# Expert numbers eight at a time, loads ahead of stores, and edge sums kept by relation, in a graph layer with experts

## The chip, the cores and the metric

The kernel runs on one core of a Trainium2 chip. Its time is the device time in microseconds: the median of three runs before the change is 3825.74 us (3823.04 to 3826.25).

## The reference

One layer works on 3125 nodes with 256 features each, `x`. `xn` is `x` after a layer norm.

- A graph network of three layers on `xn`: for 103125 edges (source, destination, one of 8 relations) `agg[r, n]` is the sum of the sources' rows over the edges of relation `r` that end in node `n`; then `h = act(sum over r of agg[r] @ W[l, r] + h @ root[l] + bias[l])`, with ReLU in the first two layers and a sigmoid in the third. The edges come sorted by destination.
- Linear attention on `xn`: `q, k, v` from one matrix, a softmax of `k` over the nodes, `context = k^T v` for each of 4 heads, `q @ context @ W_out + b_out`. Both results are added to `x`.
- Experts: after another layer norm each node goes to 2 of 8 experts by a router (softmax, the two largest, weights normalized). An expert is a layer norm with its own gain and bias, `gelu(. @ W1[e] + b1[e]) @ W2[e] + b2[e]`, with 256 inner to 1024 hidden and back. The two outputs, weighted, are added to `x`.

Everything is float32.

## The kernel before

Nodes are handled in 25 tiles of 128 (`NT`). Instructions of each engine are written out by hand in its own block, and engines meet through counting semaphores.

**Edges.** The edges are 806 tiles of 128 (`ETILES`). For each tile GpSimd (POOL) gathers the 128 source rows from a DRAM copy of `h` (line 463), into a ring of 22 places (`gath`); VectorE makes a one-hot matrix for eleven tiles at once (line 930) that says, for each edge, to which of 16 neighbouring nodes and 8 relations it belongs (`WN` x `REL` = `WC` = 128 columns; the 16 nodes begin at the tile's window). TensorE multiplies rows by one-hot (line 1261) into one of three banks, and VectorE adds the 128 x 2 x 128 result into `agg`, at the window (line 959). `agg` is a ring over 256 nodes, in which a node's 8 relations lie side by side, so a tile's add is two runs of 128. Window offsets come into VectorE's registers by one load for eleven tiles (line 945).

**Nodes.** The tiles are cut into 25 spans of 33 (the last has 14), and span `m` finishes node tile `m - 1`. At tile 8 of a span (`READY`) the sums of that node tile are complete: `whole` folds the ring's overlap back and raises `node_ready`. Then ScalarE copies `h` (line 553) and the sums, re-ordered so that relations lie apart, into `aggst` (line 561, two copies), and VectorE zeroes the ring's half at tile 14 (`ZERO`, line 913), as soon as the copies are done. TensorE computes the node tile in six pieces at tiles 12 to 17 (`PIECES`; tiles 10 to 13 in the last span): bias and `h @ root` (lines 1197, 1199), then 16 products with the relations' matrices (line 1204). ScalarE applies the activation (line 594 or 607), SP stores the rows for the next layer's gathers (line 363). The last node tile (24) is computed after the last span by `whole_node`. The next layer's gathers wait for all rows. The three layers differ in what rides along: preparation of q, k, v in layer 0, attention in layer 1, the residual, norms and router in layer 2. A flag computed at the start chooses a slow general path if an edge tile does not fit its window or the ring; with these edges it isn't taken.

**Experts.** After routing, the node rows are scattered into 56 slots of 128 rows (`SLOT_T`), each for one expert, its number in `slot_exp`. For slot `s`, SP loads the rows (`xs`, line 410) and the expert's first matrix (line 396) and stores the result (line 414), all in one queue (`feed`). TensorE turns the rows (line 1141, `turn_rows`), VectorE scales them (line 1089), TensorE computes the hidden layer (line 1362, `hidden`), ScalarE the GELU (line 731), TensorE the second layer with all experts' matrices resident (line 1373, `outer`), and VectorE adds the bias (line 1101). TensorE's order is: hidden layer of `s + 1`, turn of `s + 2`, second layer of `s`; in `outer` it first loads the expert's number (line 1368). POOL finally gathers the results of both choices (line 508).

Of the kernel before, what the change touches and what calls it, by code (L numbers as in the profile page):

```python
# [12 lines left out]
P = 128  # L13
# [24 lines left out]

WN = 16
WC = WN * REL  # L40
RING = 2 * P
RC = RING * REL
# [3 lines left out]
READY, ZERO = 8, 14  # L46
# [28 lines left out]
SLOT_T += SLOT_T % 2  # L75
# [10 lines left out]
def gps_layer(nc, x, src, dst, etype, gw, groots, gbias, wqkv, wout, bout,  # L86
              Wr, br, ln_g, ln_b, W1, b1, W2, b2, out):
    ctx = ExitStack()
    with ctx:
# [55 lines left out]
        hT = carve(D)  # L145
# [11 lines left out]
        e_loc = carve(EC * P).rearrange("p (c n) -> p c n", c=EC)  # L157
        e_win = carve(EC)
        e_win8 = carve(EC)
# [75 lines left out]
        NODE_BANK, TURN_BANK, ROUTER_BANK = 3, 4, 5  # L235
# [80 lines left out]
        def gathered(l, slot, turn):  # L316
            return (fills(slot) * l + turn + 1) * 16

# [10 lines left out]
        def _(sp):  # L329
# [182 lines left out]
        def _(act):  # L512
# [33 lines left out]
            def h_stage(l, t):  # L546
# [5 lines left out]
                wait_apart(act, "node_mm", NT * l + t)  # L552
                nc.scalar.copy(hT, tile_of(hT_all, t)).then_inc(S["h_staged"], 1)

            def stage_in(l, t, at):

                h_stage(l, t)
                for k in range(KD):
# [565 lines left out]
        def _(pe):  # L1124
# [65 lines left out]
            def node_piece(l, t, p):  # L1190
# [227 lines left out]
```

## Time and profile before

| | |
|---|---|
| median of 3 runs | 3825.74 us |
| the profiled execution: time / span | 3831.95 / 3830.1 us |
| TensorE (PE) matmul busy | 2966.7 us, 77% |
| GpSimd (POOL) busy | 2393.0 us, 62% |
| VectorE (DVE) busy | 1754.3 us, 46% |
| ScalarE (ACT) busy | 685.0 us, 18% |
| granted TensorE clock, mean | 0.839 |
| instructions | 57998 |

A busy share is a mean over stages that have different limits. The three graph layers fill the time from about 60 to 3185 us, routing follows, the experts run from about 3280 to 3754 us, and the results are gathered until the end. Times in the rows below are microseconds from the span's start, and a mean of one instruction is in nanoseconds.

### The profile page before, as it was taken

The page shows a single profiled execution, that of the slowest core. Times are in us where ns is not written, and L with a number is a line of the kernel's source. Part 1 is how long each engine was busy: PE and PEld are TensorE (multiplying, and loading weights), DVE is VectorE, ACT ScalarE, POOL GpSimd, SP SyncE. Part 2 cuts the span into 40 slices and gives each one's busy share as a digit, 9 for nine tenths or more (in the row PEclk, how much of TensorE's full clock was granted, in tenths as well). Part 3 has the DMA queues.
Part 4 walks back from the last instruction along what each step waited for, and adds up shares of the span by engine and source line. Part 5 has one row for each costly group of instructions (what it writes and reads, how often), then busy time and mean ns, then how long its engine had stood idle before and what let it go on. Part 6 is the DMA issues. An engine that isn't in the chain of part 4 may idle for free.

```text
span 3830.1 us, 57998 instructions
## 1 busy us (share of the span) xinstructions
PE 2966.7 (77%) x16126; PEld 2552.1 (67%) x16127; DVE 1754.3 (46%) x3667; ACT 685.0 (18%) x1322; POOL 2393.0 (62%) x2536
## 2 busy tenths in 40 slices
PE   2878888888868888988888687787777782799991
PEld 2767677777657777777777576676666661688881
DVE  5555554555545554454454355555555552111112
ACT  0111111111111111111111122222222121222220
POOL 3777777777757777777777477777777763100005
PEclk9888888888988877787887787888888885899996
DMA  4333333333443333333333433333333333344443
GB/s 150 114 113 116 115 113 113 117 113 113 118 122 108 109 107 108 107 109 108 108 110 107 129 106 105 105 106 105 106 105 105 105 98 136 132 152 153 159 151 120
DMA packets 210905, 447.61 MB, mean 117 GB/s; under 512 B 59599, under 2 KB 115752, under 8 KB 210666
## 3 DMA queue, kind: packets, MB, share of 16 engines
q0 software_dynamic: 120864, 330.20, 29.4%
q1 hardware_dynamic: 86544, 115.01, 8.9%
q10 hardware_dynamic: 3386, 1.24, 0.1%
q14 instruction: 81, 0.66, 0.1%
q8 instruction: 30, 0.49, 0.1%
HBM read 411.22 MB, written 35.05 MB: 117 GB/s over the span
## 4 chain that ended last, share of the span: by engine, by line
POOL 45%; PE 25%; issue 21%; DMA 3%; DVE 2%; DVEq 1%; ACT 1%; SPq 1%; ACTq 1%; POOLq 0%
POOL arena L463 42%; PE bank L1261 8%; PE bank L1373 5%; PE bank L1362 5%; PE bank L1204 4%; DMA arena<-rows_dram,arena 2%; POOL xs_dram L497 1%; POOL arena L508 1%; DVEq L945 1%; PE bank L1199 1%; PE bank L1197 1%; DVE arena L959 0%; PE bank L1141 0%; ACT arena L561 0%; ACT hT_all L731 0%
## 5 line engine op out<-in xcount | busy, mean ns | idle before, releaser
L463 POOL DMA_INDIRECT arena<-rows_dram,arena x2418 | 2289.5, 947 | 854.0 <-issue 782.3
L1261 PE MATMUL bank<-arena 128*128 128x128 f32 x9672 | 1769.8, 331 | 573.8 <-DVE arena L959 296.2
L1261 PEld LDWEIGHTS bank<-arena 128*128 128x128 f32 x9672 | 1539.9, 231 | 817.0 <-DVE arena L959 421.5
L959 DVE TENSOR_TENSOR arena<-arena,bank 128x256 f32 x2418 | 1019.0, 421 | 1383.5 <-PE bank L1261 1062.2
L1204 PE MATMUL bank<-arena 128*128 128x256 f32 x2400 | 610.6, 396 | 0.0
L1204 PEld LDWEIGHTS bank<-arena 128*128 128x128 f32 x2400 | 456.0, 203 | 52.8 <-issue 0.9
L561 ACT COPY arena<-arena 128x1024 f32<-128x1024 f32 x150 | 301.2, 2056 | 611.8 <-DVE arena L905 314.9
L930 DVE TENSOR_TENSOR arena<-bank,arena 128x1408 f32<-128x1408 f32 x222 | 355.8, 1604 | 40.5 <-DMA arena<-in_L_ffn_br_dram 24.9
L508 POOL DMA_INDIRECT arena<-ys_dram,pos x50 | 48.3, 966 | 498.0 <-DMA ys_dram<-arena 483.1
L1373 PE MATMUL bank<-arena,hT_all 128*128 x896 | 207.6, 385 | 37.0 <-issue 21.0
L1362 PEld LDWEIGHTS bank<-arena 128*128 128x128 f32 x1792 | 209.7, 193 | 3.9 <-DMA arena<-in_L_ffn_W_dram 1.2
L1373 PEld LDWEIGHTS bank<-arena,hT_all 128*128 128x128 f32 x896 | 165.4, 189 | 69.9 <-issue 49.3
L1362 PE MATMUL bank<-arena 128*128 128x128 f32 x1792 | 210.6, 276 | 0.0
L731 ACT ACTIVATE hT_all<-bank,arena 128x128 f32<-128x128 f32 x448 | 127.9, 369 | 335.8 <-PE bank L1362 335.6
L544 ACT COPY arena<-arena 128x11 int32 (+1 forms) x222 | 44.4, 201 | 739.5 <-PE bank L1261 722.4
L1141 PE MATMUL bank<-ident,arena 128*128 128x128 f32 x312 | 73.9, 325 | 123.6 <-DMA arena<-xs_dram 78.2
L1089 DVE TENSOR_SCALAR arena<-bank,arena 128x128 f32<-128x128 f32 x112 | 40.8, 406 | 279.7 <-PE bank L1141 279.7
L913 DVE MEMSET arena<- 128x2048 f32 x75 | 132.4, 1765 | 41.7 <-issue 25.9
L1141 PEld LDWEIGHTS bank<-ident,arena 128*128 128x128 f32 x312 | 37.9, 158 | 143.6 <-issue 131.0
L594 ACT ACTIVATE arena<-bank 128x256 f32<-128x256 f32 x50 | 19.3, 385 | 601.6 <-PE bank L1204 601.6
L1199 PE MATMUL bank<-arena 128*128 128x256 f32 x300 | 122.8, 550 | 0.0
L1101 DVE TENSOR_TENSOR arena<-bank,arena 128x256 f32<-128x256 f32 x56 | 23.8, 425 | 199.1 <-PE bank L1373 199.1
(173 smaller groups left out, 867.2 us busy)
## 6 DMA issues: line engine op xcount, KB each, us to landing
arena<-in_L_ffn_W_dram SPq DMA_DIRECT2D x112, 512.0 KB, 3.9
arena<-rows_dram,arena POOLq DMA_INDIRECT x2418, 2.7
arena<-in_L_ffn_W_dram SPq DMA_DIRECT2D x8, 1024.0 KB
arena<-xs_dram SPq DMA_DIRECT2D x56, 128.0 KB, 2.1
ys_dram<-arena SPq DMA_DIRECT2D x56, 128.0 KB, 1.7
rows_dram<-arena SPq DMA_DIRECT2D x50, 128.0 KB
xs_dram<-zrow SPq DMA_DIRECT2D x25, 256.0 KB, 3.1
arena<-in_L_gnn_weights_dram SPq DMA_DIRECT2D x6, 1024.0 KB, 9.1
```

The source lines that it names most:

```text
L463: nc.gpsimd.indirect_dma_start(out=gath[:, slot, :], out_offset=None, in_=rows_dram[l], in_offset=bass.IndirectOffsetOnAxis(ap=idx_ring[:, ...
L561: nc.scalar.copy(aggst[:, k, :, :], agg[:, k, at:at + TC].rearrange("p (n r) -> p r n", r=REL)).then_inc(S["stage_full"], 1)
L731: m = nc.scalar.activation(hTq[c][:, h * HC // 2 + q, :], bank[1 + 2 * c + h][:, q * P:(q + 1) * P], ACT.Gelu, bias=b1c[:, bass.ds(e, 1), ...
L913: nc.vector.memset(agg[:, :, at:at + TC], 0.0).then_inc(S["agg_zero"], 1)
L930: nc.vector.tensor_tensor(onehot[:, CH * half:CH * half + n, :], bank[IOTA_BANK][:, 0:WC].unsqueeze(1).to_broadcast([P, n, WC]), loc[:, ba ...
L959: nc.vector.tensor_tensor(acc, acc, bank[EDGE_BANKS[u % 3]][:, 0:KD * WC].rearrange("p (k n) -> p k n", k=KD), ALU.add).then_inc(S["tile_a ...
L1141: m = nc.tensor.transpose(bank[b][:, k * P:(k + 1) * P], rows[:, k * P:(k + 1) * P], ident[:, :])
L1199: nc.tensor.matmul(o, hT[:, k * P:(k + 1) * P], wroot[:, k, :], start=False, stop=False)
L1204: m = nc.tensor.matmul(o, aggst[:, k, r, :], wrel[:, k, r * D:(r + 1) * D], start=False, stop=c == CALLS - 1)
L1261: mm = nc.tensor.matmul(bank[EDGE_BANKS[u % 3]][:, k * WC:(k + 1) * WC], gath[:, slot, k * P:(k + 1) * P], onehot[:, slot, :], start=True, ...
L1362: m = nc.tensor.matmul(o, w1s[c][:, k, q * P:(q + 1) * P], xsT[c][:, k, :], start=k == 0, stop=k == KD - 1)
L1373: m = nc.tensor.matmul(bank[5 + c][:, 0:D], hTq[c][:, q, :], w2q[q][:, bass.ds(e * D, D)], start=q == 0, stop=q == HC - 1)
```

## The change

- TensorE's block in the expert stage handles eight slots in one round of its loop instead of two. The eight experts' numbers come into registers by one load at the head of the round, in place of one load in each `outer`.
- In SP's queue the store of slot `s - 1` is issued behind the loads of rows and weights for slot `s + 2`. Before, the store of slot `s` came directly after them, and so ahead of the loads of the next slot.
- `agg` is laid out by relation: `[k, relation, node]` with 256 + 16 nodes, in place of `[k, node x relation]`. A tile's add is then 2 x 8 runs of 16. The one-hot column of an edge is `16 * relation + node`. TensorE reads the sums for a node's 16 products directly from the ring, and the copies into `aggst` are gone. `h` has two staging places by the node tile's parity, the last node's results get their own bank, the pieces run at tiles 9 to 14 (9 to 13 in the last span), and the zeroing is at tile 17 and waits for the node's products instead of the copies.

The diff, without the general path, the carving of memory and repeated renames:

```diff
-READY, ZERO = 8, 14
+READY, ZERO = 8, 17
-STAGE, POST, TURN, BACK = READY, 19, 23, 26
-PIECES = {12: (0,), 13: (1,), 14: (2,), 15: (3,), 16: (4,), 17: (5,)}
-LAST_PIECES = {10: (0,), 11: (1, 2), 12: (3, 4), 13: (5,)}
+STAGE, LAST_STAGE, POST, TURN, BACK = 4, 11, 19, 23, 26
+PIECES = {9: (0,), 10: (1,), 11: (2,), 12: (3,), 13: (4,), 14: (5,)}
+LAST_PIECES = {9: (0, 1), 10: (2,), 11: (3,), 12: (4,), 13: (5,)}
...
-SLOT_T += SLOT_T % 2
+SLOT_T += -SLOT_T % 8
...
-        agg_w = carve(KD * (RC + WC))
-        agg = agg_w.rearrange("p (k n) -> p k n", k=KD)
-        aggst_w = carve(KD * REL * P)
-        aggst = aggst_w.rearrange("p (k r n) -> p k r n", k=KD, r=REL)
+        agg_w = carve(KD * REL * RN)
+        agg = agg_w.rearrange("p (k r n) -> p k r n", k=KD, r=REL)
...
-            def feed(i, more):
+            def store_rows(s, c):
+                sp.wait_ge(S["out_back"], s + 1)
+                sp.dma_start(slot_rows(ys_dram[0:SLOTS, :], s), orow[c]).then_inc(s_ys[c], 16)
+
+            def feed(i, c, first, last):
+                s = 2 * i + c
+                if not last:
+                    sp.wait_ge(S["xs_turned"], s + 1)
+                    sp.dma_start(xs[c], slot_rows(xs_dram, s + 2)).then_inc(s_xs[c], 16)
+                    sp.wait_ge(S["hid_mm"], 2 * s + 2)
+                    load_weights(s + 2, c)
+                if not first:
+                    store_rows(s - 1, 1 - c)
+
+            for c in range(2):
+                feed(0, c, c == 0, False)
+            with sp.Fori(1, SLOT_T // 2 - 1) as i:
                 for c in range(2):
-                    s = 2 * i + c
-                    if more:
-                        sp.wait_ge(S["xs_turned"], s + 1)
-                        sp.dma_start(xs[c], slot_rows(xs_dram, s + 2)).then_inc(s_xs[c], 16)
-                        sp.wait_ge(S["hid_mm"], 2 * s + 2)
-                        load_weights(s + 2, c)
-                    sp.wait_ge(S["out_back"], s + 1)
-                    sp.dma_start(slot_rows(ys_dram[0:SLOTS, :], s), orow[c]).then_inc(s_ys[c], 16)
-
-            feed(0, True)
-            with sp.Fori(1, SLOT_T // 2 - 1) as i:
-                feed(i, True)
-            feed(SLOT_T // 2 - 1, False)
+                    feed(i, c, False, False)
+            for c in range(2):
+                feed(SLOT_T // 2 - 1, c, False, True)
+            store_rows(SLOT_T - 1, 1)
...
-            def stage_in(l, t, at):
-
-                h_stage(l, t)
-                for k in range(KD):
-                    wait(act, "node_ready", NT * l + t + 1)
-                    wait_apart(act, "node_mm", NT * l + t)
-                    nc.scalar.copy(aggst[:, k, :, :], agg[:, k, at:at + TC].rearrange("p (n r) -> p r n", r=REL)).then_inc(S["stage_full"], 1)
+                wait_apart(act, "node_mm", NT * l + t - is_int(t, NT - 1))
+                nc.scalar.copy(hT[place_of(t, par) // P], tile_of(hT_all, t)).then_inc(S["h_staged"], 1)
...
-                                    stage_in(l, t, 0 if s.par else TC)
+                                    h_stage(l, t, s.par)
+                                if is_last(s) and u == LAST_STAGE:
+                                    h_stage(l, NT - 1, 0)
...
-                    stage_in(l, NT - 1, 0)
...
-            nc.vector.tensor_scalar(e_wini, e_wini, REL.bit_length() - 1, None, ALU.logical_shift_left).then_inc(S["edges_made"], 1)
-            link(nc.vector.tensor_scalar(e_win8, e_win, float(REL), None, ALU.mult))
-            nc.vector.tensor_tensor(e_loc, e_code, e_win8.unsqueeze(2).to_broadcast([P, EC, P]), ALU.subtract).then_inc(S["edges_made"], 1)
+            link(nc.vector.tensor_tensor(e_off, e_dstf, e_win.unsqueeze(2).to_broadcast([P, EC, P]), ALU.subtract))
+            nc.vector.scalar_tensor_tensor(out=e_loc, in0=e_typ, scalar=float(WN), in1=e_off, op0=ALU.mult, op1=ALU.add).then_inc(S["edges_made"], 1)
...
             def clean(l, t, at):
 
-                wait(dve, "stage_full", KD * (NT * l + t + 1))
-                nc.vector.memset(agg[:, :, at:at + TC], 0.0).then_inc(S["agg_zero"], 1)
+                wait(dve, "node_mm", NT * l + t + 1)
+                nc.vector.memset(agg[:, :, :, at:at + P], 0.0).then_inc(S["agg_zero"], 1)
...
-                                acc = agg[:, :, bass.ds(wins[j], WC)]
-                                nc.vector.tensor_tensor(acc, acc, bank[EDGE_BANKS[u % 3]][:, 0:KD * WC].rearrange("p (k n) -> p k n", k=KD),
+                                acc = agg[:, :, :, bass.ds(wins[j], WN)]
+                                nc.vector.tensor_tensor(acc, acc, bank[EDGE_BANKS[u % 3]][:, 0:KD * WC].rearrange("p (k r n) -> p k r n", k=KD, r=REL),
                                                         ALU.add).then_inc(S["tile_add"], 1)
...
+                    if is_int(t, NT - 1):
+                        pe.wait_ge(S["qkv_out"], NT)
+                        wait(pe, "mctx_out", min(l, 1))
...
-                    if r == 0:
+                    if r == 0 and general:
                         wait_apart(pe, "stage_full", KD * n + k + 1)
-                    m = nc.tensor.matmul(o, aggst[:, k, r, :], wrel[:, k, r * D:(r + 1) * D], start=False, stop=c == CALLS - 1)
+                    elif c == 0:
+                        wait_apart(pe, "node_ready", n + 1)
+                    m = nc.tensor.matmul(o, agg[:, k, r, at:at + P], wrel[:, k, r * D:(r + 1) * D], start=False, stop=c == CALLS - 1)
...
-            def outer(s, c):
-
-                e = pe.value_load(slot_exp[0:1, bass.ds(s, 1)], min_val=0, max_val=EXP - 1)
+            def outer(s, c, e):
+
...
-            def slot(i, more):
-                for c in range(2):
-                    s = 2 * i + c
-                    if more or c == 0:
-                        hidden(s + 1, 1 - c, i + 1 + c)
-                    if more:
-                        turn_rows(s + 2, c, i + 2)
-                    outer(s, c)
+            def slots(i, last):
+
+
+                _, experts = nc.values_load_multi_w_load_instructions(
+                    slot_exp[0:1, bass.ds(8 * i, 8)], engines=(pe.engine,), min_val=0, max_val=EXP - 1,
+                    skip_runtime_bounds_check_because="clamped when they were made")
+                for j in range(8):
+                    s, c = 8 * i + j, j % 2
+                    if not (last and j == 7):
+                        hidden(s + 1, 1 - c, 4 * i + (j + 1) // 2 + 1)
+                    if not (last and j >= 6):
+                        turn_rows(s + 2, c, 4 * i + (j + 2) // 2 + 1)
+                    outer(s, c, experts[j])
...
-            slot(0, True)
-            with pe.Fori(1, SLOT_T // 2 - 1) as i:
-                slot(i, True)
-            slot(SLOT_T // 2 - 1, False)
+            slots(0, False)
+            with pe.Fori(1, SLOT_T // 8 - 1) as i:
+                slots(i, False)
+            slots(SLOT_T // 8 - 1, True)
```

## Rows read from the trace of the kernel before

**Rows 1.** Chain that ended last, by line (share of the span).

```profile
POOL arena L463 42%; PE bank L1261 8%; PE bank L1373 5%; PE bank L1362 5%; PE bank L1204 4%; DMA arena<-rows_dram,arena 2%; POOL xs_dram L497 1%; POOL arena L508 1%; DVEq L945 1%; PE bank L1199 1%; PE bank L1197 1%; DVE arena L959 0%; PE bank L1141 0%; ACT arena L561 0%; ACT hT_all L731 0%
```

**Rows 2.** Busy us by stage: PE, PEld, DVE, ACT, POOL; clock; DMA share, GB/s.

```profile
60.70:1070.00 1009.30, 821.52 (x4485) 706.69 (x4486) 516.78 (x986) 159.84 (x312) 763.52 (x806) 0.86 0.39 116
...
3288.00:3747.00 459.00, 416.45 (x2705) 371.57 (x2705) 62.32 (x162) 123.67 (x433) 0.00 (x0) 1.00 0.43 153
```

**Rows 3.** Waits, whole run: engine, line, waited for: us, times, longest.

```profile
POOL arena L463 <- ACT arena L544: 71.8, 46, 53.4
```

**Rows 4.** Timeline of TensorE, slot 0: start, us, instruction, count, [idle before].

```profile
3288.03 0.38 PE L1141 MATMUL bank<-ident,arena 128*128 128x128 f32 x2
3288.25 3.62 PE L1373 MATMUL bank<-arena,hT_all 128*128 x16
3291.71 3.73 PE L1362 MATMUL bank<-arena 128*128 128x128 f32 x32
3295.28 0.38 PE L1141 MATMUL bank<-ident,arena 128*128 128x128 f32 x2
```

**Rows 5.** Timeline of TensorE, the last slots.

```profile
3730.93 3.72 PE L1373 MATMUL bank<-arena,hT_all 128*128 x16 [0.72 <-ACT hT_all L731]
3734.48 3.73 PE L1362 MATMUL bank<-arena 128*128 128x128 f32 x32
3738.31 0.41 PE L1141 MATMUL bank<-ident,arena 128*128 128x128 f32 x2
3739.39 3.71 PE L1373 MATMUL bank<-arena,hT_all 128*128 x16 [0.67 <-issue]
...
3746.52 7.07 PE L1373 MATMUL bank<-arena,hT_all 128*128 x32
```

**Rows 6.** Chain of waits between two slots, in order: start, us, what.

```profile
3513.64 0.35 SPq L414
...
3514.19 2.20 DMA arena<-xs_dram
...
3516.93 0.68 issue
```

**Rows 7.** The same chain over the whole run: a load of eleven numbers.

```profile
2674.39 2.51 DVEq L945
```

**Rows 8.** Timeline of TensorE at the end of the first layer.

```profile
1068.51 0.71 PE L1261 MATMUL bank<-arena 128*128 128x128 f32 x4 [1.45 <-DMA arena<-rows_dram,arena]
...
1078.93 1.89 PE L1204 MATMUL bank<-arena 128*128 128x256 f32 x8
...
1082.81 0.67 PE L1197 MATMUL bank<-arena,ones 1*128 1x256 f32 x2 [0.91 <-ACT arena L553]
...
1084.75 8.56 PE L1204 MATMUL bank<-arena 128*128 128x256 f32 x32
```

**Rows 9.** The page's groups of VectorE: count | busy us, mean ns | idle before.

```profile
L959 DVE TENSOR_TENSOR arena<-arena,bank 128x256 f32 x2418 | 1019.0, 421 | 1383.5 <-PE bank L1261 1062.2
...
L913 DVE MEMSET arena<- 128x2048 f32 x75 | 132.4, 1765 | 41.7 <-issue 25.9
```

**Rows 10.** Timeline of VectorE, routing: two reads that are not contiguous.

```profile
3206.26 0.58 DVE L1068 TENSOR_TENSOR arena<-arena 128x200 f32<-128x200 f32 x1
...
3209.23 0.64 DVE L1076 TENSOR_TENSOR arena<-iota_w,arena 128x472 f32<-128x472 f32 x1
```

**Rows 11.** Busy time (as rows 2): a loop's round, and eleven tiles catching up.

```profile
500.00:582.50 82.50, 67.90 (x364) 58.30 (x363) 42.22 (x81) 13.42 (x26) 62.49 (x66) 0.83 0.39 114
...
2171.93:2181.59 9.66, 7.54 (x44) 6.93 (x44) 6.17 (x12) 0.20 (x1) 7.48 (x8) 0.82 0.37 108
```

**Rows 12.** Timeline of VectorE at the start.

```profile
25.54 0.17 DVE L762 TENSOR_SCALAR arena<-arena 128x7 int32<-128x7 int32 x1
...
25.82 1.09 DVE L764 TENSOR_TENSOR arena<-arena 128x896 f32<-128x896 f32 x1
```

**Rows 13.** DMA queues from 2300 to 3000 us: packets, MB, share.

```profile
q14 instruction: 41, 0.34, 0.2%
```

More of the change, by code:

```diff
@@ L41 @@
 RING = 2 * P
-RC = RING * REL
+RN = RING + WN
 TC = P * REL
-READY, ZERO = 8, 14
+READY, ZERO = 8, 17
 SPAN_INV = -(-(1 << 16) // SPAN)
@@ L144, in gps_layer @@
         xT = carve(D)
-        hT = carve(D)
+        hT = [carve(D) for _ in range(2)]
         bias_row = carve(LAYERS * D)
@@ L317, in gathered, with place_of, node_bank @@
             return (fills(slot) * l + turn + 1) * 16
+        def place_of(t, par):
+            return P * (t % 2 if isinstance(t, int) else 1 - par)
+        def node_bank(t):
+            return bank[LAST_BANK if is_int(t, NT - 1) else NODE_BANK]
         def tile_of(a, t):
@@ L704, in general @@
                                 b = bank[GEN_BANKS[k][h]][:, :].rearrange("p (n r) -> p r n", r=REL)
-                                m = nc.scalar.copy(aggst[:, k, :, h * P // 2:(h + 1) * P // 2], b)
+                                m = nc.scalar.copy(agg[:, k, :, h * P // 2:(h + 1) * P // 2], b)
                             m.then_inc(S["stage_full"], 1)
@@ L902, in whole @@
                     k = (PAIRS + 1) * l + (t - 1) // 2 + 1 if isinstance(t, int) else (PAIRS + 1) * l + odd[0] + 1
-                    nc.vector.tensor_tensor(agg[:, :, 0:WC], agg[:, :, 0:WC], agg[:, :, RC:RC + WC], ALU.add).then_inc(S["folded"], 1)
+                    nc.vector.tensor_tensor(agg[:, :, :, 0:WN], agg[:, :, :, 0:WN], agg[:, :, :, RING:RN], ALU.add).then_inc(S["folded"], 1)
                     wait(dve, "folded", k)
-                    nc.vector.memset(agg[:, :, RC:RC + WC], 0.0).then_inc(S["node_ready"], 1)
+                    nc.vector.memset(agg[:, :, :, RING:RN], 0.0).then_inc(S["node_ready"], 1)
                     wait(dve, "node_ready", NT * l + t + 1)
@@ L945, in span @@
                             _, wins = nc.values_load_multi_w_load_instructions(
-                                win_row[0:1, bass.ds(SPAN * s.m + CH * a, tiles)], engines=(dve.engine,), min_val=0, max_val=RC - REL,
+                                win_row[0:1, bass.ds(SPAN * s.m + CH * a, tiles)], engines=(dve.engine,), min_val=0, max_val=RING - 1,
                                 skip_runtime_bounds_check_because="masked when they were made")
@@ L1198, in node_piece @@
                     for k in range(KD):
-                        nc.tensor.matmul(o, hT[:, k * P:(k + 1) * P], wroot[:, k, :], start=False, stop=False)
+                        nc.tensor.matmul(o, hT[0 if general else place_of(t, par) // P][:, k * P:(k + 1) * P], wroot[:, k, :], start=False, stop=False)
                 for c in PIECE_CALLS[p]:
                     k, r = divmod(c, REL)
-                    if r == 0:
+                    if r == 0 and general:
                         wait_apart(pe, "stage_full", KD * n + k + 1)
-                    m = nc.tensor.matmul(o, aggst[:, k, r, :], wrel[:, k, r * D:(r + 1) * D], start=False, stop=c == CALLS - 1)
+                    elif c == 0:
+                        wait_apart(pe, "node_ready", n + 1)
+                    m = nc.tensor.matmul(o, agg[:, k, r, at:at + P], wrel[:, k, r * D:(r + 1) * D], start=False, stop=c == CALLS - 1)
                 if p == len(PIECE_CALLS) - 1:
@@ L1233, in after_node, with whole_node @@
                     router(t)
-            def whole_node(l, t):
+            def whole_node(l, t, general):
                 for p in range(len(PIECE_CALLS)):
-                    node_piece(l, t, p)
+                    node_piece(l, t, p, 0, general)
             pe.wait_ge(S["gb_in"], 16)
@@ L1285, in _ @@
                     after_node(l, NT - 2)
-                    whole_node(l, NT - 1)
+                    whole_node(l, NT - 1, False)
                     if l == 1:
```

31 lines of the change are left out of this document (15 added, 16 removed).

## The prediction

> **What bounds the kernel now.** I read three views in this order: the chain of work that ended last, busy time by stage, and then the order of instructions where a stage is not explained by its busiest engine. In the chain [rows 1] the reader sees POOL's line 463, the gathers of the edge rows, with 42% of the span; no other line comes to more than 8%. By stage [rows 2] the first layer is 1009.3 us for 806 gathers, 1.252 us each, and the other two layers look alike. POOL's wait for fresh indices [rows 3] is 71.8 us in all, of which 53.4 is the start-up: inside a layer POOL never stops, and every other engine has air (TensorE 821.5 us busy, VectorE 516.8 of the 1009.3). So whatever the change does between the first and the last gather of a layer is hidden behind POOL as long as TensorE and VectorE stay under 1.252 us a tile. Worth anything are the three layer ends, the start, and the expert stage, where POOL does nothing and TensorE is busy 416.5 of 459.0 us [rows 2].
>
> That last figure looks like a bound engine; the order of its instructions says otherwise. In steady state second-layer products of one slot begin 8.46 us after those of the slot before (3730.93 to 3739.39), and the turn (line 1141) begins 1.08 us ahead of them [rows 5]. In slot 0, whose rows were there early, the turn begins only 0.22 us ahead of them, the products run into the next slot's hidden layer after 3.46 us, and that into the next turn after 3.57 us [rows 4]. No gap is left there, although slot 0 loads its expert's number too. From 3288.25 to 3746.52 [rows 4, 5] lie 54 intervals, 458.3 us, 8.49 each; gapless ones would be 3.46 + 3.57 + 0.22 = 7.25. Rows 6 show what fills the rest. The store of a slot's result waits for that result (the store is issued at 3513.64); the next rows' load stands behind it in SP's queue and lands at 3516.39; only then does TensorE turn them, and then come 0.68 us of "issue" with nothing running, the load of the expert's number, which TensorE's queue reaches only once the rows have released it.
>
> **The change part by part.**
>
> *Loads ahead of the store.* Four transfers a slot as before, on the same SP queue; only the store moves behind the next slot's rows and weights. The rows of slot s+2 are then asked for one whole slot (over 7 us) before their turn, against a landing of 2.20 us [rows 6]. The store does not become late: the weights it now stands behind wait for hidden layer s, which TensorE finishes before the products of s-1 whose result is stored. So TensorE's queue meets no wait that is still open, and its instruction stream runs ahead of the array as in slot 0. Per interval the turn's 1.08 falls to 0.22, and 3730.93 to 3738.31 (7.38) falls to 7.03: together 8.46 to 7.25. What hides the loads: the 3.46 us of products queued ahead. If that cover fails, the rival below applies.
>
> *Eight numbers at once.* Eight loads become one of eight. VectorE's load of eleven takes 2.51 us [rows 7]; eight are 1.8 by proportion, an estimate. It stands between the products of one group and the hidden layer of the next, behind 3.46 us of queued products, so I cost it at nothing; uncovered it would be 7 x 1.8 = 13 us. With the first edit made, this one adds little: a load that the queue reaches early is already free in slot 0 [rows 4]. The two edits share one gap, and I do not add their gains.
>
> The bounds for the stage: 53 intervals with a turn fall to 7.25 at best, the 54th has no turn and takes 7.1 as before (3739.39 to 3746.52 [rows 5]); 458.3 - (53 x 7.25 + 7.1) = 67 us. At worst only the 0.68 goes, 36 us. I take 7.30 for small transitions (the products of rows 5 need 3.55 us to the hidden layer, 3730.93 to 3734.48, those of rows 4 only 3.46): 458.3 - 394.0 = 64 us saved, near the best end, since rows 4 are this very code without the late rows. After that POOL's gathers of results begin earlier by as much and are unchanged.
>
> *Sums kept by relation.* The 150 staging copies of ScalarE go, with their wait. Inside a layer that is hidden. At a layer's end: the node's pieces start one tile earlier, which fills the 1.45 us in which TensorE waited for the last gathers (before 1068.51); the last node's copy of h is ready early, so most of the 0.91 us ahead of line 1197 goes (0.75), and about 0.3 of the wait for the staged sums behind it [rows 8]. That is 2.5 us after the first layer. After the second I give only 1.0: there TensorE ran the last tiles with no wait to fill. After the third nothing net: the router stands ahead of the last node anyway, and the zeroing now waits for the node's products and goes ahead of the residual add on VectorE. Its cover is gone there; from twice a few tenths up to a whole memset is possible. A shorter pause ahead of it could also help the pace of the last node, whose 16 calls took 8.56 us against 7.6 at the pace of the last four calls of the node before, 1.89 us [rows 8]: up to 1 us a layer. I take -3.5 us for the three ends, between -9 and +2.
>
> Added waits. VectorE's zeroing at tile 17 waits for pieces issued by tile 14; the add of tile 16 already needed TensorE's tile 16, behind those pieces, so the wait is over when reached; the adds behind it do not move. TensorE's wait for node_ready at tile 10 concerns VectorE's fold at tile 8 and stands behind the first piece. The waits on the attention's parts before the last node are long met. The moved limit for windows (ZERO from 14 to 17) changes no instruction count.
>
> *The add over runs of 16.* Same 256 elements, but in sixteen runs. The trace has no such add. Lower bound: 421 ns as now. Nearest in kind is line 1076, one operand of which repeats a run of eight: 0.64 us for 472 elements [rows 10], which from line 959's 0.421 for 256 [rows 9] is 1.01 ns an element, no sign of a toll. Worst is line 1068, which reads each element apart: 0.58 us for 200, where 0.36 would follow from that pace; 0.22 too much, 1.08 ns an element [rows 10]. I take 0.42 to 0.45, because a run of 16 is nearer to the former. Cover: where VectorE catches up it does eleven tiles in 9.66 us [rows 11], 0.88 a tile against 1.25; zeroing (1.77 us [rows 9]) and fold (about 1 us) over a span of 33 tiles take 0.08 more. That leaves 0.29 us a tile, and by estimate 0.20 in the last layer with its norms.
>
> *Start.* Lines 762 and 763 (25.54 to 25.82) give way to one more pass over 128x896, 1.09 us as line 764 [rows 12], on the path to the first gather: 1.09 - 0.28 = +0.8 us.
>
> Sum: -64 - 3.5 + 0.8 = -67 us against the profiled execution, which took 3831.95 us (span 3830.1), 6.2 above the median of 3825.74. The same difference from the median gives **3759 us**.
>
> **The rivals.**
>
> *Only the loads go* (the queue is still stopped once a slot, by weights, by ScalarE's GELU or by the rows). For it: rows 5 name the GELU (line 731) ahead of 3730.93. Against: those products use the GELU of their own slot, which ended a slot earlier, and the weights are asked for sooner than now. 36 us saved in the stage: 3787 us.
>
> *The longer loop is fetched again each round.* TensorE's expert loop grows from two slots to eight, from 200 matrix instructions (100 products, 100 weight loads) to 800. In the layers its loop has 727 such in a round of 82.5 us [rows 11], and the DMA queues list no instruction packet from 400 to 800 us; in the last layer some engine's loop does fetch, 41 packets [rows 13]. Five rounds at the landing of 2.20 us that rows 6 show for a load are 11 us: 3770 us. The Trainium skill, Runtime: NRT & Kernel Launch, Instruction fetch mechanics, says that a taken branch outside the two pages held costs a fetch before execution goes on. By that rule the stall would be certain; TensorE's loop in the layers speaks against it here.
>
> *The add jumps.* If both the read and the write of the sums pay line 1068's 1.08 ns an element, the add grows by 0.55 us, and VectorE sets the pace: (0.55 - 0.29) x 1612 tiles + (0.55 - 0.20) x 806 = +701 us, 4460 us, slower. It decides from 0.20 us of growth on; with one side paying (0.28) only the last layer loses, 64 us, and the time is 3823, no change. Against it: runs of eight cost nothing in line 1076.
>
> *Another wait takes the whole gap* and the interval stays 8.49: 3823 us. Rows 4 speak against it.
>
> **How the numbers follow.** Forecast 0.82 (its own range 3748 to 3771), loads only 0.07, fetched loop 0.05, one side of the add 0.02, both sides 0.02, gap refilled 0.02. The range 3747 to 3788 takes in the first three. A measurement of this kernel tells about 0.2%, 8 us, from no change: faster 0.94, same 0.04, slower 0.02.
>
> **What would show it.** Right: second-layer products start 7.3 us apart, no DMA and no "issue" ahead of lines 1141 and 1373; gathers still 1.252 us; line 959 under 0.5 us; the staging copies gone. Wrong: intervals over 7.6, a gap every eighth slot (the loads or the fetch are not covered), TensorE waiting for VectorE's add inside layers, or gathers that wait for indices.

## The result, and the profile after

The changed kernel takes 3753.87 us (median of 8 runs, 3750.74 to 3757.49) against 3823.12 us for the kernel before in the same comparison (8 runs, 3821.88 to 3826.49): ratio 0.9817, 95% interval 0.9806 to 0.9828, which is 69.3 us less. The forecast was 3759 with a range of 3747 to 3788. The two profiled executions lie further apart, 3831.95 and 3751.63 us: the one of before was 8.8 us above its median. About 3.5 us of that stand at its first layer's end (31.02 us in the table below, against 27.1 to 28.1 in four other kernels with the same graph layers); the rest was not placed.

First the page's chain of work that ended last, by line, which answers to [rows 1]:

```profile
PE bank L1373 5%; PE bank L1383 5%; POOL xs_dram L510 1%; POOL arena L521 1%; PE bank L1146 0%; PE bank L1215 0%; DVE arena L1045 0%; DMA arena<-ys_dram,pos 0%; DMA xs_dram<-hT_all,pos 0%; DMA arena<-xs_dram 0%; PE bank L1208 0%; PE bank L1236 0%; DVE arena L1042 0%; DVE arena L918 0%; DMA ys_dram<-arena 0%
```

It is followed back only to the end of the third graph layer this time, so the gathers that had 42% are missing from it; that says nothing of what bounds the layers. Busy time by stretch does (columns as in [rows 2]); the second stretch runs from the first second-layer products of the expert stage to the end of the last:

```profile
61.49:1069.24 1007.75, 807.55 (x4482) 701.16 (x4483) 516.80 (x985) 72.80 (x268) 762.63 (x805) 0.87 0.39 116
```

```profile
3274.30:3672.50 398.20, 398.12 (x2732) 374.20 (x2730) 62.76 (x163) 124.64 (x436) 0.00 (x0) 1.00 0.50 177
```

The first layer lasts 1007.75 us from first to last gather, 1007.86 before: POOL's pace hides whatever changed inside, ScalarE's halved work (159.84 to 72.80 us) included. In the expert stage TensorE is busy 398.12 of 398.20 us where it was 416.45 of 459.0 [rows 2], in a stretch that ended ahead of the last products: the stage is now TensorE's alone. From the first of these products to the start of the last two slots' it was busy 415.72 of 458.27 us and is now busy 391.01 of 391.01. So 24.7 of the 67.3 us gained had counted as busy before: the idle time of such a row (42.6 us here) can understate a gap. In [rows 5] a hidden layer is 3.73 us long as in [rows 4], but the turn behind it begins 3.83 us after its start instead of 3.57. The bytes are the same in less time, so the transfers rise from 153 to 177 GB/s. The timeline of TensorE shows the same slot by slot, from the middle of the stage and from its last two slots:

```profile
3321.27 3.73 PE L1373 MATMUL bank<-arena 128*128 128x128 f32 x32
3324.84 0.38 PE L1146 MATMUL bank<-ident,arena 128*128 128x128 f32 x2
3325.06 3.62 PE L1383 MATMUL bank<-arena,hT_all 128*128 x16
3328.51 3.73 PE L1373 MATMUL bank<-arena 128*128 128x128 f32 x32
3332.08 0.38 PE L1146 MATMUL bank<-ident,arena 128*128 128x128 f32 x2
3332.30 3.62 PE L1383 MATMUL bank<-arena,hT_all 128*128 x16
...
3658.33 3.62 PE L1383 MATMUL bank<-arena,hT_all 128*128 x16
...
3665.35 7.07 PE L1383 MATMUL bank<-arena,hT_all 128*128 x32
```

No bracket with an idle time stands behind any line: the "issue" and the GELU of [rows 5] are gone, the turn begins 0.22 us ahead of the products, and every slot looks like slot 0 of before [rows 4]. All 53 intervals with a turn are 7.24 or 7.25 us, the last (3658.33 to 3665.35) is 7.02. On SP's queue the reader sees why (timeline of its DMA issues, same stretch):

```profile
3322.28 0.35 SPq L413 DMA_DIRECT2D ys_dram<-arena  x1
3323.19 0.34 SPq L419 DMA_DIRECT2D arena<-xs_dram  x1
3325.83 0.85 SPq L402 DMA_DIRECT2D arena<-in_L_ffn_W_dram  x2
3329.45 0.36 SPq L413 DMA_DIRECT2D ys_dram<-arena  x1
3330.00 0.33 SPq L419 DMA_DIRECT2D arena<-xs_dram  x1
```

Store and rows still stand next to each other, as at 3513.64 and 3514.19 of [rows 6], but the rows asked for at 3323.19 are those of a slot whose turn is at 3332.08. They have 8.9 us for a landing of about 2.

In the graph layers, these groups of the page answer to [rows 9], with the products of the expert stage below them (count | busy us, mean ns | idle before):

```profile
L964 DVE TENSOR_TENSOR arena<-arena,bank 128x256 f32 x2418 | 1020.3, 422 | 1361.6 <-PE bank L1272 1036.9
...
L1383 PE MATMUL bank<-arena,hT_all 128*128 x896 | 202.5, 379 | 0.0
...
L918 DVE MEMSET arena<- 128x2048 f32 x75 | 132.4, 1765 | 59.2 <-PE bank L1215 25.3
```

The add over sixteen short runs takes 422 ns, the one over one long run took 421. The zeroing is unchanged at 1765 ns.

The end of the first layer on TensorE, to be read against [rows 8]:

```profile
1076.68 1.89 PE L1215 MATMUL bank<-arena 128*128 128x256 f32 x8
1079.23 0.41 PE L1146 MATMUL bank<-ident,arena 128*128 128x128 f32 x2 [0.66 <-issue]
1079.57 0.69 PE L1206 MATMUL bank<-arena,ones 1*128 1x256 f32 x2
1080.19 1.13 PE L1208 MATMUL bank<-arena 128*128 128x256 f32 x4
1081.16 7.07 PE L1215 MATMUL bank<-arena 128*128 128x256 f32 x32
...
1088.89 0.41 PE L1146 MATMUL bank<-ident,arena 128*128 128x128 f32 x2 [0.66 <-issue]
```

The wait for ScalarE's copies ahead of the last node is gone (0.91 in [rows 8]), and its products take 7.07 instead of 8.56 us; how much of that the change brought is read from e3 below.

### The profile page after: what moved, and what is told of

Its sections match the earlier page's. It is cut to its first block and busy times, and to the rows that moved or that the text cites. A ratio compares the mean times of both kernels' runs of the same rounds, so it can differ in the third digit from the quotient of the medians.

```text
span 3749.9 us, 57175 instructions
## 1 busy us (share of the span) xinstructions
PE 2884.4 (77%) x16126; PEld 2527.1 (67%) x16127; DVE 1756.6 (47%) x3666; ACT 395.9 (11%) x1172; POOL 2392.5 (64%) x2536
## 5 line engine op out<-in xcount | busy, mean ns | idle before, releaser
L1272 PE MATMUL bank<-arena 128*128 128x128 f32 x9672 | 1747.7, 330 | 623.6 <-DVE arena L964 411.1
L1272 PEld LDWEIGHTS bank<-arena 128*128 128x128 f32 x9672 | 1535.7, 230 | 842.8 <-DVE arena L964 511.5
L1215 PE MATMUL bank<-arena 128*128 128x256 f32 x2400 | 594.9, 388 | 0.0
L1215 PEld LDWEIGHTS bank<-arena 128*128 128x128 f32 x2400 | 441.8, 196 | 47.5
L1373 PEld LDWEIGHTS bank<-arena 128*128 128x128 f32 x1792 | 211.2, 194 | 2.9
L1373 PE MATMUL bank<-arena 128*128 128x128 f32 x1792 | 211.4, 277 | 0.0
L918 DVE MEMSET arena<- 128x2048 f32 x75 | 132.4, 1765 | 59.2 <-PE bank L1215 25.3
L1146 PEld LDWEIGHTS bank<-ident,arena 128*128 128x128 f32 x312 | 46.6, 177 | 123.4 <-issue 120.6
L1208 PE MATMUL bank<-arena 128*128 128x256 f32 x300 | 103.7, 477 | 0.0
L510 POOL DMA_INDIRECT xs_dram<-hT_all,pos x50 | 48.6, 971 | 73.7 <-DVE pos L1078 58.7
L1208 PEld LDWEIGHTS bank<-arena 128*128 128x128 f32 x300 | 60.8, 225 | 37.7 <-issue 31.3
```

What stands on the lines that cost most here:

```text
L918: nc.vector.memset(agg[:, :, :, at:at + P], 0.0).then_inc(S["agg_zero"], 1)
L1146: m = nc.tensor.transpose(bank[b][:, k * P:(k + 1) * P], rows[:, k * P:(k + 1) * P], ident[:, :])
L1208: nc.tensor.matmul(o, hT[0 if general else place_of(t, par) // P][:, k * P:(k + 1) * P], wroot[:, k, :], start=False, stop=False)
L1215: m = nc.tensor.matmul(o, agg[:, k, r, at:at + P], wrel[:, k, r * D:(r + 1) * D], start=False, stop=c == CALLS - 1)
L1272: mm = nc.tensor.matmul(bank[EDGE_BANKS[u % 3]][:, k * WC:(k + 1) * WC], gath[:, slot, k * P:(k + 1) * P], onehot[:, slot, :], start=True, ...
L1373: m = nc.tensor.matmul(o, w1s[c][:, k, q * P:(q + 1) * P], xsT[c][:, k, :], start=k == 0, stop=k == KD - 1)
```

## The experiments

Eight kernels. The first four were timed beside the kernel before on one chip (3824.89 us, 15 runs), the last four in another comparison (3827.15 us, 9 runs); the changed kernel's time and ratio are those of the section above. Times are medians, ratios are to the kernel before of the same comparison, with 95% intervals.

| kernel | us | ratio | expert stage, us | interval of slots, median | first layer's end, second's | first gather |
|---|---|---|---|---|---|---|
| before | (see above) | 1 | 458.27 | 8.51 | 31.02, 31.15 | 60.68 |
| changed | 3753.87 | 0.9817 | 391.01 | 7.245 | 25.31, 24.56 | 61.49 |
| e1_ffn_only | 3758.86 | 0.9823 | 391.01 | 7.245 | 27.51, 31.37 | 61.08 |
| e2_sums_only | 3821.24 | 0.9986 | 456.91 | 8.49 | 25.08, 28.23 | 61.19 |
| e3_stores_only | 3758.09 | 0.9824 | 391.01 | 7.245 | 27.52, 31.21 | 60.45 |
| e4_loads_only | 3789.85 | 0.9907 | 422.73 | 7.77 | 27.11, 30.89 | 60.93 |
| e5_three_loads | 3784.46 | 0.9887 | 418.84 | 7.245 | 25.56, 28.01 | 61.46 |
| e6_late_pieces | 3756.93 | 0.9817 | 391.01 | 7.245 | 25.81, 25.45 | 61.41 |
| e7_rows_only | 3760.41 | 0.9828 | 392.31 | 7.245 | 28.10, 31.32 | 60.40 |
| e8_stats_first | 3749.32 | 0.9796 | 391.01 | 7.245 | 24.38, 28.54 | 54.34 |

The right half is worked out from the start times in each trace: the stage from the second-layer products of the first slot to those of the last two, which stand as one row of 32, a layer's end from its last gather's start to the next layer's first.

**The change in two halves.** e1_ffn_only is the kernel before with both edits of the expert stage and the old sums; e2_sums_only is the changed kernel with the expert stage as it was.

```diff
+                    load_weights(s + 2, c)
+                if not first:
+                    store_rows(s - 1, 1 - c)
...
+                _, experts = nc.values_load_multi_w_load_instructions(
+                    slot_exp[0:1, bass.ds(8 * i, 8)], engines=(pe.engine,), min_val=0, max_val=EXP - 1,
...
+                    outer(s, c, experts[j])
```

These are the lines that e1 adds to the kernel before, and that e2 takes back from the changed kernel.

> Both edits of the expert stage (eight numbers at once, loads ahead of the store) on the kernel before; the graph layers stay as they were. Theory: the stage alone carries the gain, its intervals fall from 8.49 to 7.24 us as in the changed kernel, 54 of them, so 67 us: about 3756 us. Rival: the layer ends carry a good part (the profiled executions of before and after differ by 80 us, 13 of them outside the expert stage), then the 69 us between the medians hold only some 56 of this stage: about 3767 us.

Measured: 3758.86 us, ratio 0.9823 (0.981 to 0.9836), which is 66.0 us less. The expert stage is the changed kernel's to the hundredth.

> Only the sums kept by relation, the expert stage as before. Theory: most of the shorter layer ends in the profiled execution of after is TensorE's clock, which was at its lower level over the ends of the first two layers in that one execution of before; the part itself is worth 1 to 4 us: 3819 to 3822 us. Rival: the ends are shorter by 12 us in every execution: about 3811 us. By either, intervals in the expert stage stay 8.49 us and gathers 1.25 us.

Measured: 3821.24 us, ratio 0.9986 (0.9977 to 0.9995), which is 3.65 us less. The two halves come to 69.7 us, the whole change brought 69.3: no sign that they disturb each other. The expectation's reason holds for the first layer's end alone. At the second, TensorE was at the lower clock for 10.4 to 10.9 us between the two gathers in all five kernels with the old sums, not in that one execution only, and in this kernel for 7.8.

**The two edits of the stage apart.** e3_stores_only moves the store and leaves one number loaded in each `outer`; e4_loads_only has the eight-slot round and SP's queue as before.

```diff
-                        load_weights(s + 2, c)
-                    sp.wait_ge(S["out_back"], s + 1)
-                    sp.dma_start(slot_rows(ys_dram[0:SLOTS, :], s), orow[c])
+                    load_weights(s + 2, c)
+                if not first:
+                    store_rows(s - 1, 1 - c)
```

That is e3, and this is e4:

```diff
-                e = pe.value_load(slot_exp[0:1, bass.ds(s, 1)], min_val=0, max_val=EXP - 1)
...
+                _, experts = nc.values_load_multi_w_load_instructions(
+                    slot_exp[0:1, bass.ds(8 * i, 8)], engines=(pe.engine,), min_val=0, max_val=EXP - 1,
```

> On the kernel before, only the store is moved behind the next slot's loads; TensorE still loads each slot's number by itself. Theory: once no rows are late, TensorE's instruction stream runs ahead and the number's load is hidden as in slot 0: intervals 7.25, about 3757 us, all of the stage's gain. Rival: the two edits add, each removing its own share; 0.68 us of load stays in each interval: 7.9 to 8.0 us, about 3793 us.

Measured: 3758.09 us, ratio 0.9824 (0.9809 to 0.984), 66.8 us less. Busy time over the stage:

```profile
3282.00:3670.00 388.00, 388.00 (x2679) 365.47 (x2678) 61.52 (x160) 120.87 (x425) 0.00 (x0) 1.00 0.52 179
```

TensorE has no gap at all, although it loads a number in every slot. Moving the store is enough for the whole gain of the stage. TensorE's waits of before (3288 to 3747 us) put 37.0 us down to two other things:

```profile
PE bank L1373 <- issue: 21.0, 31, 0.8
PE bank L1373 <- ACT hT_all L731: 16.0, 22, 0.8
```

Both are gone, with nothing changed in ScalarE's GELU (line 731) or in the load of the number: the name behind a wait was not what brought it about here.

> On the kernel before, only the eight numbers at once; the store stays ahead of the next rows' load. Theory: the rows are late as before, only the 0.68 us behind the turn goes: intervals 7.8 us, about 3787 us. Rival that the number's load is what holds TensorE: intervals near 7.25 us, about 3757 us.

Measured: 3789.85 us, ratio 0.9907 (0.9892 to 0.9922), 35.0 us less; the stage shrinks by 35.5. The 0.68 us of "issue" of [rows 6], 53 times, would be 36.0, so the total is as expected; its parts are not. From the turn to the products it is 0.27 us on average where it was 1.10, which is 45.0 us less over 54 intervals, but from the products to the next hidden layer 3.79 where it was 3.56, 12.5 us more. Two slots of TensorE's timeline and its waits from 3290 to 3660 us (us in total, times, longest):

```profile
3400.40 0.38 PE L1141 MATMUL bank<-ident,arena 128*128 128x128 f32 x2
3400.61 3.70 PE L1372 MATMUL bank<-arena,hT_all 128*128 x16
3404.55 3.83 PE L1362 MATMUL bank<-arena 128*128 128x128 f32 x32 [0.24 <-DMA arena<-in_L_ffn_W_dram]
```

```profile
PE bank L1362 <- DMA arena<-in_L_ffn_W_dram: 4.5, 15, 0.8
PE bank L1141 <- DMA arena<-xs_dram: 2.6, 6, 0.9
```

The products now follow the turn directly, but rows and weights still come late: SP's queue still stops for each result, and e3, without these stops, has no such wait. These two lines list 7.1 us, but the stage is 31.7 us longer than the changed kernel's: most of it shows only as rows that begin later behind one another (3.79 us from products to hidden layer against 3.46, 3.72 from hidden layer to turn against 3.52). So both edits draw on one and the same gap: 66.8 and 35.0 us alone, both together 66.0. With the store moved, the second edit brings nothing that can be measured.

**Which transfer was late.** e7_rows_only issues, on the kernel before, the next rows, then the neighbour's store, then the next weights.

```diff
+                if not last:
+                    sp.wait_ge(S["xs_turned"], s + 1)
+                    sp.dma_start(xs[c], slot_rows(xs_dram, s + 2)).then_inc(s_xs[c], 16)
+                if not first:
+                    store_rows(s - 1, 1 - c)
+                if not last:
+                    sp.wait_ge(S["hid_mm"], 2 * s + 2)
+                    load_weights(s + 2, c)
```

> The kernel before with SP's queue in this order for each slot: the next rows' load, then the store of the neighbour's result, then the next weights (the changed kernel has the weights ahead of the store too). Theory A (only the rows were late): intervals stay at 7.25 us as with the whole move, gain 67 us, time 3758. Theory B (the weights are on the path as well): they are issued about 3.6 us later in a slot than in the changed kernel, with 4.1 us to landing; intervals of 7.4 to 7.8 with waits for the weights ahead of the hidden layer, gain 35 to 58 us, time 3767 to 3790.

Measured: 3760.41 us, ratio 0.9828 (0.9813 to 0.9843), 66.7 us less. The stage is 1.3 us longer than with the whole move, 0.55 of it in this interval (timeline of TensorE):

```profile
3345.87 3.62 PE L1381 MATMUL bank<-arena,hT_all 128*128 x16
3349.77 3.84 PE L1370 MATMUL bank<-arena 128*128 128x128 f32 x32 [0.28 <-DMA arena<-in_L_ffn_W_dram]
```

Moving the rows alone is nearly enough; the weights behind the store just make it, missing once by 0.28 us, and ten other intervals are 0.04 to 0.13 us longer than 7.24. Theory A holds to within that 1.3 us; the weights' own move buys the margin.

**How far the load of eight is hidden.** e5_three_loads is the changed kernel with the load three times in a round.

```diff
-                _, experts = nc.values_load_multi_w_load_instructions(...)
+                sets = [nc.values_load_multi_w_load_instructions(...)[1] for _ in range(3)]
...
-                    outer(s, c, experts[j])
+                    outer(s, c, sets[j % 3][j])
```

> The changed kernel with the load of the eight experts' numbers issued three times in each round of eight slots (slot j takes its number from set j modulo 3). In the changed kernel one such load takes 1.94 us, begins as the first of a slot's 16 queued products begins to run (3325.08 against 3325.06), and those products last 3.45 us. Theory A (the load is hidden only as far as the queued products reach): three loads take 5.8 us, 2.4 us more than the cover, so one interval in eight becomes about 9.7 us and the others stay at 7.24; six such intervals make 14 us, time 3768 (3765 to 3771). Theory B (TensorE's instruction stream runs further ahead than that, or loads cost the array nothing): no interval over 7.4, time 3754. Theory C (any load stops the array for its whole length, and the single load was made good elsewhere): 3.9 us more in each of seven rounds, 27 us, time 3781.

Measured: 3784.46 us, ratio 0.9887 (0.9872 to 0.9902), 27.5 us above e6_late_pieces beside it. Two of the six round boundaries inside the stage, in the timeline of TensorE:

```profile
3331.09 3.62 PE L1383 MATMUL bank<-arena,hT_all 128*128 x16
3337.47 6.74 PE L1373 MATMUL bank<-arena 128*128 128x128 f32 x32 [2.76 <-issue]
...
3344.26 3.62 PE L1383 MATMUL bank<-arena,hT_all 128*128 x16
...
3457.82 3.62 PE L1383 MATMUL bank<-arena,hT_all 128*128 x16
3464.44 3.83 PE L1373 MATMUL bank<-arena 128*128 128x128 f32 x32 [2.99 <-issue]
```

and busy time, with the granted clock, of the hidden layers behind these two pauses:

```profile
3337.47:3343.60 6.13, 6.13 (x29) 6.13 (x29) 0.00 (x0) 1.15 (x4) 0.00 (x0) 0.50 0.01 5
...
3464.30:3468.20 3.90, 3.76 (x33) 3.77 (x34) 0.00 (x0) 1.14 (x4) 0.00 (x0) 1.00 0.03 9
```

The mechanism of theory A is what the rows show: a pause once in eight slots, 2.55 to 3.05 us in the six (2.4 expected), the other intervals at 7.24. The time is that of theory C, and for another reason. Behind the first pause the granted clock was 0.50, the 1.2 GHz level, and the same 32 products took 6.74 instead of 3.73 us. The six long intervals are 13.18, 12.13, 10.50, 10.50, 13.33 and 11.66 us: the two of 10.50, with no fall of the clock, are 3.25 us too long, six times that is 19.5, and by that estimate the other 8.3 of the 27.8 us are products at the lower clock. Another 4.5 us go ahead of the first slot. That makes 32 us in the trace against 27.5 in the medians; the difference was not followed up. A total that fits a theory is no evidence for it until the rows do.

**One tile earlier.** e6_late_pieces is the changed kernel with the pieces of the last span where they were.

```diff
-LAST_PIECES = {9: (0, 1), 10: (2,), 11: (3,), 12: (4,), 13: (5,)}
+LAST_PIECES = {10: (0,), 11: (1, 2), 12: (3, 4), 13: (5,)}
```

> The changed kernel with the last span's pieces of the node sums at the tiles of the kernel before (10, 11, 12, 13 with one, two, two and one piece) instead of one tile earlier. Theory A, the prediction's step: the pieces moved ahead fill TensorE's wait for the last gathers; without it the end of the first layer is 1.4 us longer (25.3 becomes 26.7 from the last gather to the next layer's first), the second's the same or up to 1.5 longer; sum +1.4 to +3 us, time 3755 to 3757. Theory B (the gain at the layer ends comes from the missing copies alone): ends as in the changed kernel within 0.4 us, time 3754.

Measured: 3756.93 us, ratio 0.9817 (0.9804 to 0.983), as the changed kernel's. The timeline of TensorE at the first layer's end:

```profile
1076.94 1.89 PE L1215 MATMUL bank<-arena 128*128 128x256 f32 x8
1079.49 0.41 PE L1146 MATMUL bank<-ident,arena 128*128 128x128 f32 x2 [0.66 <-issue]
...
1081.42 7.07 PE L1215 MATMUL bank<-arena 128*128 128x256 f32 x32
```

The last gather started at 1069.10 here and at 1069.24 in the changed kernel, so the turn at 1079.49 stands 10.39 us behind it against 9.99. The earlier pieces bring 0.40 us, not 1.4; at this end theory B is nearer. The second end is 0.9 us longer than the changed kernel's (25.45 against 24.56), which theory A allowed; against the kernel before, the two times do not differ beyond their intervals.

What the missing copies bring is read from e3_stores_only, whose graph layers are those of before but whose TensorE ran this end at full clock:

```profile
1078.91 0.41 PE L1148 MATMUL bank<-ident,arena 128*128 128x128 f32 x2 [0.66 <-issue]
1080.23 0.67 PE L1204 MATMUL bank<-arena,ones 1*128 1x256 f32 x2 [0.92 <-ACT arena L560]
...
1082.17 7.14 PE L1211 MATMUL bank<-arena 128*128 128x256 f32 x32 [0.21 <-ACT arena L568]
...
1089.97 0.41 PE L1148 MATMUL bank<-ident,arena 128*128 128x128 f32 x2 [0.66 <-issue]
```

From turn to turn 11.06 us, in the changed kernel 9.66 and in e6_late_pieces 9.66 too: 1.40 less, with both waits for ScalarE gone. And its products take 7.14 us, not the 8.56 of [rows 8].

**A further version.** At the start VectorE waits for the edges until 21.9 us, and does the layer norm's statistics (10.2 us) only behind the edges' work. e8_stats_first is the changed kernel with the statistics ahead of that work.

```diff
+            for g in range(NG):
+                dve.wait_ge(s_x[g], 16 if g < NG - 1 else 32)
+                for t in range(TG * g, TG * (g + 1)):
+                    last = nc.vector.bn_stats(stats[:, t, :], xtok[:, t, :])
...
+                last = nc.vector.bn_aggr(mv[:, t, :], stats[:, t, :])
```

> The changed kernel with the statistics of the first layer norm (bn_stats, bn_aggr and the addition of epsilon, 10.2 us of VectorE) moved ahead of the edges' work, into the time in which VectorE waits for the edges (until 21.9 us). Theory A: they are on the path to the first gather, which begins at about 52 instead of 61.5 us; everything behind it is unchanged; time 3745 (3743 to 3748). Theory B: the edges' work or the landing of the tokens takes their place, so that the first gather moves by less than 3 us: 3751 to 3754.

Measured: 3749.32 us, ratio 0.9796 (0.9781 to 0.9811), 7.6 below e6_late_pieces beside it and below both kernels. Timelines of VectorE and of POOL:

```profile
15.43 1.73 DVE L763 BATCH_NORM_STATS2 stats<-xtok 128x6 f32<-128x256 f32 x5 [1.35 <-DMA xtok<-in_x_dram]
21.14 1.73 DVE L763 BATCH_NORM_STATS2 stats<-xtok 128x6 f32<-128x256 f32 x5 [3.98 <-DMA xtok<-in_x_dram]
...
24.79 0.62 DVE L770 CAST arena<-arena 128x896 f32<-128x896 int32 x1
```

```profile
54.34 1.11 POOL L476 DMA_INDIRECT arena<-rows_dram,arena  x1 [47.02 <-ACT arena L557]
```

The first gather comes 7.15 us earlier than in the changed kernel instead of 9.5, and the time falls between the two theories. The last tokens land only by 21.14, so the last group's statistics and the aggregation push the edges' work from 21.92 to 24.79.

## Why the prediction was right, and where it was not

The difference was forecast at 67 us and measured at 69.3. The time came out 5.1 us below 3759; about half of that is the kernel before, whose median was 3823.12 in this comparison against the 3825.74 that the forecast started from.

**The stage: -64 forecast, -67.3 measured (458.27 to 391.01).** The mechanism holds in each link: the rows behind the stopped store were what was late (e7), the move alone closes the gap (e3), the edits share it and do not add (e3, e4 and e1). The term was mis-sized by its allowance of 0.05 us an interval for "small transitions". It came from 3.55 us of products in [rows 5] against 3.46 in [rows 4]; in the changed kernel they need 3.45 in every slot (3325.06 to 3328.51), so the longer figure belonged to the late slots themselves. Without that allowance the sum gives the 67 us that the prediction called the best end.

**The load of eight at nothing.** It takes 1.94 us in the trace where 1.8 was estimated, begins at 3325.08 as the first of the 16 queued products begins (3325.06), and ends 1.5 us before they do; in other rounds it begins up to 0.37 us behind them, which leaves 1.1 us. The cover is there and is short: e5 used it up. The price given for a lost cover, the uncovered time alone, would have been too low, since in four of the six pauses the clock fell as well.

**The layer ends: -2.5, -1.0 and 0 forecast.** The first is 2.2 us shorter than in e1 and e3 at like clock (27.5 to 25.3), close to the forecast, but made up otherwise. The earlier tile was priced at the whole 1.45 us that TensorE waited [rows 8]; it brought 0.40 (e6). The copies were priced at 0.75 and 0.3; they brought 1.40. Both rows came from a single execution in which the granted clock was at its lower level for 8.5 us of this end, in the changed kernel's for 2.5; four other kernels with the same graph layers have ends of 27.1 to 28.1 us, not 31.0.

The second end was mis-sized: 31.2 becomes 28.0 to 28.5 in e2, e5 and e8 (-3.0), 24.6 in the changed kernel and 25.5 in e6; in these two TensorE reached this end without a stretch at the lower clock around the last gather. I gave it 1.0 for want of a wait to fill; the waits for the copies were there as well, and in all five traces with the old sums (before, e1, e3, e4, e7) a stretch of 3.4 us at the lower clock follows them at this end; with the new sums it is gone. The lengths go with the time at the lower clock between the two gathers: 10.4 to 10.9 us with the old sums, 7.5 to 8.1 in e2, e5 and e8, 2.3 and 0.6 in the changed kernel and e6. What decides whether the clock is low ahead of that last gather was not tried.

After the third layer the zeroing stands in the changed kernel's chain that ended last (DVE arena L918 above), so its cover is gone there as the prediction said. From the last gather to the first scatter the five kernels with the new sums take 57.0 to 60.4 us, the five with the old 58.3 to 60.4: no cost that stands out of this spread.

**The start: +0.8 forecast, +0.7 measured.** Over the kernels with the new edges' work (after, e2, e5, e6) the first gather starts at 61.39 us on average, over those with the old (before, e1, e3, e4, e7) at 60.71. The rows that answer to [rows 12], on VectorE's timeline:

```profile
25.73 1.08 DVE L768 TENSOR_TENSOR arena<-arena 128x896 f32<-128x896 f32 x1
26.85 1.09 DVE L769 SCALAR_TENSOR_TENSOR arena<-arena 128x896 f32<-128x896 int32 x1
```

Two passes over 128x896 follow each other where one pass and two short instructions stood.

**A step that was missing.** With the new sums the first 64 hidden products of the expert stage take 9.7 to 9.9 us (e2, after) instead of 8.4 to 8.7 (e3, before), since the higher clock is granted 2 to 3 us later behind the same wait. From the first scatter to the first second-layer products the changed kernel, e2, e6 and e8 take 79.0 to 79.3 us, the five kernels with the old sums 77.9 to 78.3: +1.2 on average. Why is open.

Together the sums' part was forecast at -2.7 (-3.5 and +0.8) and measured at -3.65 in e2. Its terms add up from the traces: -2.2, -3.0, +0.7 and +1.2 are -3.3. The close total rests partly on errors of both signs.

**The rivals.** Only the loads go, 3787: this is e4 almost exactly (3789.85), so its price was right, although e4's parts differ; SP's queue did come free, so it did not occur. The add jumps: 422 ns against 421, no toll for runs of 16. The gap refilled: nothing else was late in any interval. The loop fetched again: the DMA queues over the expert stage (packets, MB, share) of the changed kernel, and then of the kernel before, list

```profile
q8 instruction: 9, 0.15, 0.1%
```

```profile
q8 instruction: 2, 0.03, 0.0%
```

So more code is fetched, since the round now stands three times (first, loop, last). The loop itself is not fetched again: from 3372 to 3555 us, over three of its rounds of 58 us, the queues list no instruction packet, and no interval, at a loop's end or elsewhere, is over 7.25. By the rule of the Trainium skill, Runtime: NRT & Kernel Launch, Instruction fetch mechanics, that a taken branch outside the two pages held forces a fetch and stalls the engine, there would be packets in every round; the trace disagrees. The same section of the Trainium skill gives TensorE room for 2048 instructions, and with that the rows agree: a round has 800 matrix instructions and few others.

**An added wait that costs nothing.** At the second layer's end, too, the zeroing now stands ahead of VectorE's work on the tokens (lines 918 and 860), as the prediction weighed for the third. TensorE shows it:

```profile
2122.13 0.67 PE L1193 MATMUL bank<-arena 128*128 128x256 f32 x2 [2.60 <-DVE xtok L860]
```

The next layer's first gather is not later for it: it comes 6.1 us behind the last node's products here, 6.5 in e3.

## What to carry to other kernels

Where an in-order queue alternates between stores that wait for results and loads that the next step needs, put each load ahead of the store: the busy share of the compute engine (0.91 here) does not show the fault, the order of issues between two steps does. When two edits remove parts of one wait, run each alone before adding their gains. Take the size of a small wait from several executions, since a single profile also carries that execution's granted clock.

## What the hardware showed beyond that

- In e5, around pauses of 2.55 to 3.05 us on TensorE in an otherwise gapless stage, 3.4 or 6.8 us at the 1.2 GHz level were granted in four of six cases; the pause of 2.76 us made its interval 5.9 us longer.
- One load of eight register values took 1.94 us, 0.24 each, a single one 0.30. The Trainium skill, Runtime: NRT & Kernel Launch, Instruction fetch mechanics, states about 200 ns for each register even in bulk; the trace is near that.
